# Turning softmax probabilities by a transposing DMA instead of by TensorE, in a graph-network kernel

## Chip, cores and metric

One Trainium2 chip, all 8 of its cores. Each core computes 2 of the 16 graphs of the batch, and the cores don't talk to each other. The metric is device time in microseconds of the slowest core for one launch.

## What is computed

`x` is 16 graphs x 512 nodes x 256 features in float32, `adj` is 16 x 512 x 512. Four blocks follow one another, each behind a layer norm and a ReLU, each added to its input:

```python
# block 0: attention of 8 heads of 32, masked by adj
attn = softmax(where(mask, q @ k.T / sqrt(32), -inf));  y0 = relu(attn @ v) @ Wo
# block 1: three layers of
s = leaky_relu(si[:, None] + sj[None, :] + b);  P = softmax(where(mask_self, s, -inf))
h = layernorm(x + P @ x);  x = layernorm(h + gelu(h @ W1 + b1) @ W2 + b2)
# block 2: one layer of
P = softmax(where(mask, (h @ A) @ h.T, -inf));  y2 = elu(P @ h)
# block 3: one layer of
P = softmax(where(mask, leaky_relu(ei[:, None] + ej[None, :]), -1e9));  y3 = elu(P @ Wh)
```

Blocks 1 to 3 hold five passes of the kind "make the 512x512 matrix P of a graph, then multiply it with 512x256 features". They are the place of the change.

## The kernel before, in words

Each core has two graphs, called stream 0 (A) and stream 1 (B). Float32 products are made from float16 pairs: each operand is an upper half (the value rounded to float16) and a lower half (what is left), and `mm3` (L427) issues three matmuls for one product: upper by upper, upper by lower, lower by upper.

The first part, block 0 (the "heads", L779, L1200, L1448), runs a hand-written loop of 98 steps (from `-ROW_LEAD` to `LAST_STEP`). Constants at L64 to L107 say at which step what is issued: `QUADS_AT` the groups of four row scores, `QK_0_AT`, `V_0_AT`, `QK_1_AT`, `V_1_AT` the projections, `MASKS_*` the making and turning of masks, `TURN_1_AT` the turned input of B, `TOP_AT` the row maxima, `SPREAD_AFTER` the last step of normalising. Its last 34 steps, from `FIRST_WOVEN` on, are woven with the later part.

The later part (blocks 1 to 3) is written once per stream and engine as a generator, `later(s)`, that yields at each of 181 steps. `ORDER` (L109) is a string of 396 digits: 0 runs the next step of A, 1 of B, 2 of the heads. Every engine runs its own part of every step in that order (`weave`, L317), so the string fixes each engine's queue; semaphores do the rest. A pass has these steps: `r` (scores and exponentials), `t` (12 steps of `tail`, below), `n` (normalising), `u` (turning the normalised rows for the next product), and then in block 1 `f` (22 steps of feed-forward: up, gelu, down). I write t1.5 for step 5 of the tail of the second layer.

The tail makes P @ x for four row tiles t of 128 rows. P lies in rows: `PR[:, s, t, :]` is 128 x 512 in float32. TensorE needs it turned, with the summed index on the partitions. Before the change:

- at step 2t TensorE transposes the four 128x128 blocks of tile t into a PSUM bank (L1026, banks P0 and P1 by turns);
- at step 2t ScalarE copies the bank to float16, the upper half (`PTH`, L1331);
- at step 2t+1 VectorE subtracts that from the bank and leaves the lower half (`PTL`, L1624), which frees the bank for tile t+2;
- at step 2t+5 TensorE multiplies: `weigh(t)` waits for the lower half and issues 12 matmuls of 256 columns (L1039, shown at L428 to L430) into G0 or G1;
- VectorE takes the sum of tile t at step 2t+6 (`aggregated`, L1631, or `elu_tiles`, L1743); for the fourth tile in the step n.0, where the row moments of the norm follow.

ScalarE makes the exponentials of tiles 2 and 3 in t.0 and t.2 (`exponential`, L1322); for block 2 all four come before (`dense`, L1378). SyncE's queue holds the loads: after the constants it has four 1 MB loads of late weights, each behind the splitting of the one before (L651 to L659), and at the end the output (L664).

Of the kernel before, what the change touches and what calls it, by code (L numbers as in the profile page):

```python
# [30 lines left out]
P = 128  # L31
# [7 lines left out]
L1N = 3  # L39
# [24 lines left out]
QUADS_AT = (0, 4, 8, 12, 14, 15, 20, 24, 27, 32)  # L64
# [9 lines left out]
TOP_AT = (-5, 10, 18, 35)  # L74
SPREAD_AFTER = (21, 21, 24, 22)
# [3 lines left out]
QK_0_AT = (-21, -14)  # L79
V_0_AT = (-9, -6)  # L80
# [3 lines left out]
NORM_1_AT = -9  # L84
TURN_1_AT = -3
# [4 lines left out]
MASKS_0_T_AT = -9  # L90
MASKS_1_AT = 7
# [17 lines left out]
ORDER = ("22222022202200022222002222202022220022002220200022021010111011101011011100110001",  # L109
         "10000001110001000010100111011110111011101111011011010000010101011010101010111101",  # L110
         "10010100100100010000000010000110110111100111111011101010110110000101011010100101",
         "01111101010110100001000000010000000101101011111101111011111101011001001000010000",
         "0010100000111011011110110111111111100100001010000101100011011101101011111111")


def build(nc, x, adj, Wq, Wk, Wv, Wo, attn_w, attn_b, W1, b1, W2, b2, g1, beta1, g2, beta2,
          L2W, L2b, L2attn, L3W, L3a, out):
    ctx = ExitStack()
    with ctx:
# [63 lines left out]
        PTH = arena[:, 11264:12288].bitcast(F16).rearrange("p (j n) -> p j n", j=NT)  # L183
        PTL = arena[:, 0:1024].bitcast(F16).rearrange("p (j n) -> p j n", j=NT)
# [3 lines left out]
        ZS = [Z, PR[:, 2, :, :]]  # L188
        SUMS, VALUES = (WL[:, W_UP + 2, 2 * N * i:2 * N * i + 2 * N].bitcast(F32) for i in range(2))
# [31 lines left out]
        def per_stream(name):  # L221
# [24 lines left out]
        leaky_ready, p_ready, pt_ps, pt_hi, pt_lo, agg_ps, rinv_ready = (  # L246
            per_stream(n) for n in ("leaky", "p", "pt", "pt_hi", "pt_lo", "agg", "rinv"))
# [151 lines left out]
        def idle(n):  # L399
            for _ in range(n):  # L400
                yield
# [176 lines left out]
        with nc.Block() as block:  # L578
            @block.sync
            def _(sp):  # L580
# [70 lines left out]
                sp.wait_ge(w_lo, LO_DONE[W_DOWN])  # L651
                sp.wait_ge(row_max, LAST_TILE)
                load_weight(W_UP + 1, 0, W1[1], loaded["up"])
                sp.wait_ge(w_lo, LO_DONE[W_UP + 1])
                load_weight(W_DOWN + 1, 0, W2[1], loaded["down"])
                sp.wait_ge(w_lo, LO_DONE[W_DOWN + 1])
                load_weight(W_UP + 2, 0, W1[2], loaded["up"])
                sp.wait_ge(w_lo, LO_DONE[W_UP + 2])
                load_weight(W_DOWN + 2, 0, W2[2], loaded["down"])  # L659
# [9 lines left out]
            def _(pool):  # L669
# [85 lines left out]
                def later(s):  # L755
                    norm(s, 1)
                    yield from idle(2)
                    for l in range(L1N):
                        yield from rank1(s, l)
                        yield from idle(len(tail_steps))  # L760
                        norm(s, 2 + 2 * l)
                        yield
                        yield from idle(1 + len(turn_steps))
                        yield from late_weights(s, l)
                        norm(s, 3 + 2 * l)
                        yield from idle(2)
# [8 lines left out]
            def _(pe):  # L775
# [243 lines left out]

                def tail(s, use):  # L1020
# [26 lines left out]
                    for i in range(NT + 2):  # L1047
                        if i < NT:
                            turned(i)
# [126 lines left out]
            def _(act):  # L1176
# [147 lines left out]

                def tail(s, use):
                    for i in range(len(tail_steps)):
                        t, odd = divmod(i, 2)
                        if t < NT and not odd:
                            act.wait_ge(pt_ps[s], NT * use + t + 1)
                            free.wait(f"PTH{t}")  # L1330
                            nc.scalar.activation(PTH[:, t, :], PB[t % 2][:, :], ACT.Copy).then_inc(pt_hi[s], 1)  # L1331
                            free.by(f"PTH{t}", (agg_ps[s], NT * use + t + 1))
# [96 lines left out]
            def _(dve):  # L1429
# [184 lines left out]

                def tail(s, use, taken):
                    if use == 0:
                        dve.wait_ge(w_lo, LO_DONE[W_DOWN])
                    for i in range(NT + 2):
# [3 lines left out]
                        if i < NT:  # L1622
                            dve.wait_ge(pt_hi[s], NT * use + i + 1)
                            v.tensor_tensor(PTL[:, i, :], PB[i % 2][:, :], PTH[:, i, :], ALU.subtract)\  # L1624
                                .then_inc(pt_lo[s], 1)
# [228 lines left out]
```

## Time and profile before

| | us |
|---|---|
| median of 3 runs (454.07 to 455.47) | 454.79 |
| the profiled execution | 454.92 |
| its span on the slowest core (core 2) | 453.4 |
| spans of the eight cores | 448.5 to 453.4 |
| TensorE busy | 384.7 (85%) |
| VectorE busy | 314.7 (69%) |
| ScalarE busy | 253.9 (56%) |
| POOL busy | 84.5 (19%) |

The profile is one execution on the slowest core. Matmuls are pipelined, so the durations of single matmuls overlap; in the chain of waits a piece has only the time that it added. "Issue" in that chain is time in which the engine waited for nothing that the profile shows.

### The profile page before, as it was taken

The numbers are of one execution on the slowest core, as the hardware profiler recorded it, in microseconds if no ns is written. First come the engines' busy times: TensorE is split into PE (matmuls) and PEld (weight loads), VectorE is DVE, ScalarE is ACT, GpSimd is POOL, SyncE is SP. The second block draws the span as 40 slices with busy tenths as digits, with TensorE's granted clock in tenths as the row PEclk, the third lists the DMA queues.
The fourth block names the chain that finished last, engine by engine and source line by source line (L and its number), as shares of the span: only waits on it lengthen the run. The fifth ranks groups of instructions, "written<-read, shape, count | busy, mean of one in ns | idle before, by whom it ended". The sixth has DMA issues, their size and how long they took to land.

```text
span 453.4 us, 7606 instructions; the slowest of 8 cores (448.5 to 453.4 us)
## 1 busy us (share of the span) xinstructions
PE 384.7 (85%) x2666; PEld 245.8 (54%) x2666; DVE 314.7 (69%) x913; ACT 253.9 (56%) x464; POOL 84.5 (19%) x112
## 2 busy tenths in 40 slices
PE   5888999999897299989598999958998995999675
PEld 4443242364246267646476656647665672757664
DVE  5797864627427855685998668599538568779767
ACT  2334456544961673536676554748555545475875
POOL 3210240433200342500323400023100101010000
PEclk9888999999999589999889999969999999799699
DMA  7357869562000045030003000000000000000002
GB/s 211 116 135 180 252 117 265 67 172 95 0 1 2 0 47 140 5 90 0 1 2 47 1 0 2 0 1 2 1 0 1 1 1 1 1 0 2 1 1 93
DMA packets 22660, 23.33 MB, mean 51 GB/s; under 512 B 7120, under 2 KB 18528, under 8 KB 22368
## 3 DMA queue, kind: packets, MB, share of 16 engines
q1 hardware_dynamic: 18288, 19.57, 15.5%
q0 software_dynamic: 4208, 3.28, 5.2%
q8 instruction: 21, 0.34, 0.3%
q14 instruction: 15, 0.12, 0.1%
q10 hardware_dynamic: 128, 0.02, 0.0%
HBM read 22.96 MB, written 3.15 MB: 58 GB/s over the span
## 4 chain that ended last, share of the span: by engine, by line
PE 61%; DVE 15%; ACT 12%; issue 9%; DMA 2%; POOL 0%; SPq 0%; ACTq 0%; DVEq 0%
PE Y L865 5%; PE Y L428 5%; PE Y L430 5%; PE U L428 5%; PE Y L429 5%; PE U L430 5%; PE U L429 5%; PE U L801 3%; PE G L428 3%; PE P L1026 3%; PE G L429 3%; PE G L430 3%; PE U L803 2%; DVE arena L1697 2%; PE U L440 2%
## 5 line engine op out<-in xcount | busy, mean ns | idle before, releaser
L1677 DVE TENSOR_TENSOR arena<-g_full,arena 128x512 f16<-128x512 f32 x48 | 34.7, 722 | 55.4 <-ACT g_full L1356 52.4
L1356 ACT ACTIVATE arena<-U,b_col 128x512 f16<-128x512 f32 x48 | 33.0, 687 | 63.2 <-issue 32.7
L1219 ACT ACTIVATE arena<-U 128x512 f32<-128x512 f32 x64 | 36.0, 596 | 36.0 <-PE U L803 35.4
L415 POOL TENSOR_TENSOR rstd<-ve,minus_half 128x4 f32<-128x4 f32 x20 | 20.7, 1035 | 179.6 <-DVE mean_neg L545 179.6
L428 PE MATMUL Y<-weights_hi,arena 128*128 128x256 f16 x192 | 52.3, 273 | 1.8 <-ACT arena L1356 1.7
L430 PE MATMUL Y<-weights_hi,arena 128*128 128x256 f16 x192 | 52.3, 273 | 0.0
L429 PE MATMUL Y<-weights_lo,arena 128*128 128x256 f16 x192 | 52.3, 273 | 0.0
L1026 PE MATMUL P<-ident,probs 128*128 128x128 f32 x160 | 29.3, 322 | 25.0 <-DVE arena L1624 16.2
L428 PE MATMUL G<-arena 128*128 128x256 f16 x160 | 46.9, 293 | 3.4 <-DVE arena L1720 1.7
L429 PE MATMUL G<-arena 128*128 128x256 f16 x160 | 46.5, 291 | 0.0
L430 PE MATMUL G<-arena 128*128 128x256 f16 x160 | 46.3, 290 | 0.0
L428 PE MATMUL U<-hT_hi,weights_hi 128*128 128x512 f16 x112 | 42.8, 382 | 3.3 <-DVE hT_lo L1445 2.8
L430 PE MATMUL U<-hT_hi,weights_lo 128*128 128x512 f16 x112 | 43.0, 384 | 0.0
L429 PE MATMUL U<-hT_lo,weights_hi 128*128 128x512 f16 x112 | 42.9, 383 | 0.0
L1026 PEld LDWEIGHTS P<-ident,probs 128*128 128x128 f32 x160 | 22.0, 166 | 30.5 <-issue 21.4
L1624 DVE TENSOR_TENSOR arena<-P,arena 128x512 f16<-128x512 f32 x40 | 27.0, 685 | 12.9 <-ACT arena L1331 12.8
L1331 ACT ACTIVATE arena<-P 128x512 f16<-128x512 f32 x40 | 23.4, 588 | 18.8 <-PE P L1026 18.7
L1356 ACT ACTIVATE g_full<-U,b_col 128x512 f32<-128x512 f32 x48 | 32.6, 679 | 0.0
L682 POOL TENSOR_TENSOR weights_lo<-arena,weights_hi 128x512 f16<-128x512 f32 x20 | 25.0, 1276 | 35.5 <-DMA arena<-in_L_gnn_W 21.9
L729 POOL TENSOR_TENSOR arena<-arena 128x256 f16<-128x256 f32 x24 | 15.5, 678 | 77.2 <-DVE less_top L1607 77.2
L803 PE MATMUL U<-probs,ident_bf 128*128 128x512 bf16 x64 | 24.6, 384 | 0.0
L428 PEld LDWEIGHTS Y<-weights_hi,arena 128*128 128x128 f16 x192 | 18.7, 98 | 8.4 <-ACT arena L1356 2.5
(265 smaller groups left out, 903.8 us busy)
## 6 DMA issues: line engine op xcount, KB each, us to landing
arena<-in_L_gnn_W SPq DMA_DIRECT2D x5, 1024.0 KB, 7.1
weights_hi<-in_L_gnn_W POOLq DMA_DIRECT2D x6, 512.0 KB, 9.2
qk_parts<-arena SPq DMA_DIRECT2D x8, 256.0 KB, 5.5
arena<-qk_parts SPq DMA_DIRECT2D x12, 128.0 KB, 3.6
x<-in_x SPq DMA_DIRECT2D x2, 512.0 KB, 8.0
z<-in_adj SPq DMA_DIRECT2D x1, 1024.0 KB, 9.8
probs<-in_adj SPq DMA_DIRECT2D x1, 1024.0 KB, 6.3
mask_self<-in_L_gnn_W SPq DMA_DIRECT2D x1, 1024.0 KB, 14.1
```

Source lines behind the costliest of these rows:

```text
L428: nc.tensor.matmul(dst, ah, bh, start=start, stop=False, skip_group_check=True)
L429: nc.tensor.matmul(dst, ah, bl, start=False, stop=False, skip_group_check=True)
L430: return nc.tensor.matmul(dst, al, bh, start=False, stop=stop, skip_group_check=True)
L682: nc.gpsimd.tensor_tensor(lo, src, hi, ALU.subtract).then_inc(w_lo, 1)
L803: nc.tensor.matmul(bank[:, :], ident_bf[:, :], MASK_T[s][:, j, :], start=False, stop=True, skip_group_check=True).then_inc(sT_ps, 1)
L865: last = nc.tensor.matmul(bank[DK * q:DK * q + DK, :], w, PT[:, (HG * n + q) % (2 * HG), :], start=(j == 0), stop=(j == NT - 1))
L1026: last = nc.tensor.transpose(PB[t % 2][:, j * P:j * P + P], PR[:, s, t, j * P:j * P + P], ident[:, :])
L1219: nc.scalar.activation(PT[:, i % (2 * HG), :], U[i % 2][:, :], ACT.Exp, scale=SCALE)\
L1331: nc.scalar.activation(PTH[:, t, :], PB[t % 2][:, :], ACT.Copy).then_inc(pt_hi[s], 1)
L1356: nc.scalar.activation(dst, U[c % 2][:, :], ACT.Gelu, bias=b1_col[:, l, c:c + 1]).then_inc(g_ready[s], 1)
L1624: v.tensor_tensor(PTL[:, i, :], PB[i % 2][:, :], PTH[:, i, :], ALU.subtract)\
L1677: v.tensor_tensor(GL[:, c % 2, :], G32[:, c % 2, :], GH[:, c % 2, :], ALU.subtract)\
```

## The change

P is split into its two float16 halves in rows, before it is turned: ScalarE copies `PR` to `PHL[s][t][:, 0:N]` (`upper_p`), VectorE subtracts (`lower_p`). The halves of a tile lie side by side over the raw scores in `ZS`, 128 partitions x 1024 float16. SyncE then issues one `dma_start_transpose` a tile (`turn_p`), which writes the eight turned blocks to `PT2[t]`, and TensorE waits for that DMA. TensorE's transposes and their two PSUM banks go. SyncE gets a woven part of its own; three of the four late loads move into it. The order string and some step constants of the heads are redrawn:

```diff
-QUADS_AT = (0, 4, 8, 12, 14, 15, 20, 24, 27, 32)
+QUADS_AT = (0, 4, 10, 12, 14, 15, 20, 25, 27, 32)
...
-TOP_AT = (-5, 10, 18, 35)
-SPREAD_AFTER = (21, 21, 24, 22)
-QK_0_AT = (-21, -14)
-V_0_AT = (-9, -6)
+TOP_AT = (-6, 10, 18, 35)
+SPREAD_AFTER = (21, 21, 24, 19)
+QK_0_AT = (-21, -19)
+V_0_AT = (-8, -9)
...
-NORM_1_AT = -9
-TURN_1_AT = -3
+NORM_1_AT = -11
+TURN_1_AT = -6
...
-MASKS_0_T_AT = -9
-MASKS_1_AT = 7
+MASKS_0_T_AT = -12
+MASKS_1_AT = 9
...
-        PTH = arena[:, 11264:12288].bitcast(F16).rearrange("p (j n) -> p j n", j=NT)
-        PTL = arena[:, 0:1024].bitcast(F16).rearrange("p (j n) -> p j n", j=NT)
+        PT2 = [arena[:, c:c + 512].bitcast(F16).rearrange("p (e n) -> p e n", e=2) for c in (11264, 11776, 0, 512)]
...
+        PHL = [[z[:, t, :].bitcast(F16) for t in range(NT)] for z in ZS]
...
+                def turn_p(s, use, t):
+
+                    sp.wait_ge(p_lo[s], NT * use + t + 1)
+                    free.wait(f"PT{t}")
+                    sp.dma_start_transpose(PT2[t].rearrange("p e (j n) -> p (e j) n", j=NT), PHL[s][t])\
+                      .then_inc(turned_in[t], 16)
+                    free.by(f"PT{t}", (agg_ps[s], NT * use + t + 1))
+
+                def tail(s, use):
+                    for i in range(len(tail_steps)):
+                        if i % 2 and i < 2 * NT:
+                            turn_p(s, use, i // 2)
+                        yield
+
+                def late_weights(s, l):
+                    for i in range(len(forward_steps)):
+                        if (s, l, i) == (0, 0, 10):
+                            sp.wait_ge(w_lo, LO_DONE[W_DOWN + 1])
+                            load_weight(W_UP + 2, 0, W1[2], loaded["up"])
+                        if (s, l, i) == (0, 1, 0):
+                            sp.wait_ge(w_lo, LO_DONE[W_UP + 2])
+                            load_weight(W_DOWN + 2, 0, W2[2], loaded["down"])
+                        yield
...
                 def tail(s, use):
-                    def turned(t):
-
-                        pe.wait_ge(p_ready[s], NT * use + t + 1)
-                        free.wait(f"P{t % 2}")
-                        for j in range(NT):
-                            last = nc.tensor.transpose(PB[t % 2][:, j * P:j * P + P], PR[:, s, t, j * P:j * P + P],
-                                                       ident[:, :])
-                        last.then_inc(pt_ps[s], 1)
-                        free.by(f"P{t % 2}", (pt_lo[s], NT * use + t + 1))
...
-                        pe.wait_ge(pt_lo[s], NT * use + t + 1)
+                        turns_used[t] += 1
+                        pe.wait_ge(turned_in[t], 16 * turns_used[t])
...
-                            last = mm3(GB[t % 2][:, 0:D], PTH[:, t, c], PTL[:, t, c],
+                            last = mm3(GB[t % 2][:, 0:D], PT2[t][:, 0, c], PT2[t][:, 1, c],
...
+                def upper_p(s, use, t):
+
+                    act.wait_ge(p_ready[s], NT * use + t + 1)
+                    nc.scalar.activation(PHL[s][t][:, 0:N], PR[:, s, t, :], ACT.Copy).then_inc(p_hi[s], 1)
...
+                def lower_p(s, use, t):
+
+                    dve.wait_ge(p_hi[s], NT * use + t + 1)
+                    v.tensor_tensor(PHL[s][t][:, N:2 * N], PR[:, s, t, :], PHL[s][t][:, 0:N], ALU.subtract)\
+                        .then_inc(p_lo[s], 1)
```

What the new string does around the tail of the second layer, read out of the two `ORDER`s (steps of A and B in the order in which every engine takes them):

```text
before  A t1.0 t1.1 t1.2 t1.3 t1.4 | B r1.0 | A t1.5 | B r1.1 | A t1.6 | B r1.2 | A t1.7 | B r1.3 r1.4 | A t1.8
        B r1.5 | A t1.9 | B t1.0 | A t1.10 | B t1.1 | A t1.11 | B t1.2 | A n1.0 | B t1.3 t1.4 t1.5 t1.6 | A n1.1
after   A t1.0 | B f0.20 | A t1.1 | B f0.21 | A t1.2 t1.3 t1.4 | B r1.0 r1.1 | A t1.5 t1.6 | B r1.2 r1.3 r1.4 r1.5 t1.0
        A t1.7 | B t1.1 | A t1.8 t1.9 t1.10 t1.11 | B t1.2 t1.3 t1.4 t1.5 | A n1.0 | B t1.6 | A n1.1
```

In the third layer the new order likewise puts n2.0 of A after t2.5 of B. In B's tail of block 2 the steps t3.4 to t3.9 now stand ahead of, and around, A's turned input u9.0, where before that input came after t3.2. In A's tail of block 3 the sum of t4.5 stands ahead of B's `wh`, as before.

## Rows read from the trace of the kernel before

**Rows 1.** The chain that ended last, whole span, by line (beginning of the list).

```profile
by line: issue 9.1%; PE Y L865 5.2%; PE Y L428 5.1%; PE Y L430 4.8%; PE U L428 4.8%; PE Y L429 4.8%; PE U L430 4.5%; PE U L429 4.5%; PE U L801 3.1%; PE G L428 2.9%; PE P L1026 2.9%; PE G L429 2.8%; PE G L430 2.8%; PE U L803 2.4%; DVE arena 
```

**Rows 2.** Groups of instructions by line and shape: busy us, mean ns, idle before.

```profile
L1026 PE MATMUL P<-ident,probs 128*128 128x128 f32 x160 | 29.3, 322 | 25.0 <-DVE arena L1624 16.2 <-DVE small L1596 5.1 <-ACT probs L1322 3.6
...
L1624 DVE TENSOR_TENSOR arena<-P,arena 128x512 f16<-128x512 f32 x40 | 27.0, 685 | 12.9 <-ACT arena L1331 12.8
...
L1331 ACT ACTIVATE arena<-P 128x512 f16<-128x512 f32 x40 | 23.4, 588 | 18.8 <-PE P L1026 18.7
...
L1677 DVE TENSOR_TENSOR arena<-g_full,arena 128x512 f16<-128x512 f32 x48 | 34.7, 722 | 55.4 <-ACT g_full L1356 52.4 <-PE Y L430 3.0
...
L1314 ACT ACTIVATE probs<-probs,small 128x512 f32<-128x512 f32 x16 | 10.6, 714 | 3.6 <-DVE small L1596 3.6
```

**Rows 3.** Stretches of 6 us: busy PE, PEld, DVE, ACT, POOL; PEclk, DMA, GB/s.

```profile
222.00:228.00 6.00, 3.16 (x15) 2.52 (x16) 5.88 (x22) 2.07 (x4) 0.00 (x0) 0.67 0.00 0
...
246.00:252.00 6.00, 6.00 (x46) 4.38 (x44) 5.51 (x9) 2.40 (x5) 4.98 (x4) 1.00 0.03 4
```

**Rows 4.** DMA issues on SyncE's queue: KB each, median us to landing.

```profile
qk_parts<-arena SPq DMA_DIRECT2D x8, 256.0 KB, 5.5
arena<-qk_parts SPq DMA_DIRECT2D x12, 128.0 KB, 3.6
...
out<-x SPq DMA_DIRECT2D x4, 256.0 KB, 2.1
```

**Rows 5.** The line that makes the masks: duration min/median/max, first and last start.

```profile
L523 DVE TENSOR_SCALAR mask<-probs x1: 2048/2048/2048, 51.6 to 51.6; 128x2048 bf16<-128x2048 int32 x1
```

**Rows 6.** The chain in time, A's and B's first tails: start, us, what.

```profile
127.64 0.44 PE P L1026 x4
...
159.79 1.71 PE P L1026 x8
...
163.55 0.21 PE U L428
```

**Rows 7.** VectorE in time, A's first turned input: start, us, operation.

```profile
160.81 1.48 DVE L1445 SCALAR_TENSOR_TENSOR hT_lo<-tT,b_col,hT_hi 128x512 f16<-128x512 f32 x2 [0.18 <-ACT hT_hi L1195]
```

**Rows 8.** The chain in time around the tails of the second layer.

```profile
235.81 0.47 DVE arena L1635
...
237.42 0.07 DVE mean_neg L545
...
238.23 0.64 PE P L1026 x4
...
243.68 0.38 PE U L428
```

**Rows 9.** ScalarE in time, B's fourth exponential of the second layer.

```profile
236.32 0.72 ACT L1322 ACTIVATE probs<-probs,less_top 128x512 f32<-128x512 f32 x1
```

**Rows 10.** The chain in time in blocks 2 and 3.

```profile
385.18 1.08 PE P L1026 x4
...
415.52 0.24 PE P L428
...
423.05 1.12 PE P L1026 x4
```

**Rows 11.** TensorE in time: A's last turned input, and B's scores of block 3.

```profile
407.14 1.09 PE L440 MATMUL U<-ident,y 128*128 128x128 f32 x8 [0.57 <-DVE y L553]
...
429.37 0.17 PE L428 MATMUL P<-wa_hi,hT_hi 128*128 128x1 f16 x1
```

**Rows 12.** ScalarE in time: B's exponential in block 2, A's copy and B's exponential in block 3.

```profile
406.47 0.72 ACT L1378 ACTIVATE probs<-probs,nmin 128x512 f32<-128x512 f32 x1
...
424.83 0.57 ACT L1331 ACTIVATE arena<-P 128x512 f16<-128x512 f32 x1
...
442.10 0.72 ACT L1322 ACTIVATE probs<-probs,less_top 128x512 f32<-128x512 f32 x1
```

**Rows 13.** VectorE in time: the last scaling of a weighted sum.

```profile
448.94 0.48 DVE L1754 TENSOR_SCALAR arena<-G,rinv 128x256 f32<-128x256 f32 x1
```

More of the change, by code:

```diff
@@ L105 @@
 QUERY_UNIT = 16.0
[L109 to L113, printed above, removed]
+ORDER = ("20222222020220022222022020022022222022022000020222021011011011101101010101011000",
+         "01010001001101000011000111011111101101101111000111010100011001111101000011110101",
+         "00110011100100000000000010100001101111101110111011100111110100010011000110110101",
+         "01110110100100000010110000000100110000101101111011110111111110100010000100001001",
+         "0001100001101101111110111101101110011000001001001010111011100111001111101111")
 def build(nc, x, adj, Wq, Wk, Wv, Wo, attn_w, attn_b, W1, b1, W2, b2, g1, beta1, g2, beta2,
@@ L245, in build @@
         halves_done = per_stream("halves")
-        leaky_ready, p_ready, pt_ps, pt_hi, pt_lo, agg_ps, rinv_ready = (
-            per_stream(n) for n in ("leaky", "p", "pt", "pt_hi", "pt_lo", "agg", "rinv"))
+        leaky_ready, p_ready, p_hi, p_lo, agg_ps, rinv_ready = (
+            per_stream(n) for n in ("leaky", "p", "p_hi", "p_lo", "agg", "rinv"))
+        turned_in = [sem(f"turned{t}") for t in range(NT)]
         xn_ready, xhi_ready, xlo_ready, src_ready, seed_ps = (
@@ L650, in _ @@
                 sp.dma_start(beta2_bc[:, :, :], bcast(beta2)).then_inc(g2_ready, 16)
[L651 to L658, printed above, removed]
@@ L659, in _, with heads @@
-                load_weight(W_DOWN + 2, 0, W2[2], loaded["down"])
+                free = Reader(sp)
+                def heads():
+                    yield from idle(LAST_STEP - FIRST_WOVEN)
+                def turn_p(s, use, t):
[4 more added lines that the diff above has]
+                    free.by(f"PT{t}", (agg_ps[s], NT * use + t + 1))
@@ new lines, in later @@
+                def later(s):
+                    yield from idle(2)
+                    if s == 0:
+                        sp.wait_ge(w_lo, LO_DONE[W_DOWN])
+                        sp.wait_ge(row_max, LAST_TILE)
+                        load_weight(W_UP + 1, 0, W1[1], loaded["up"])
+                    for l in range(L1N):
+                        yield from idle(len(rank1_steps))
+                        yield from tail(s, l)
+                        if (s, l) == (0, 0):
+                            sp.wait_ge(w_lo, LO_DONE[W_UP + 1])
+                            load_weight(W_DOWN + 1, 0, W2[1], loaded["down"])
+                        yield from idle(2 + len(turn_steps))
+                        yield from late_weights(s, l)
+                    yield from idle(2 + len(turn_steps) + len(dense_steps))
+                    yield from tail(s, USE_L2)
+                    yield from idle(len(elu_steps) + 2 + len(turn_steps) + len(wh_steps) + len(product_steps))
+                    yield from tail(s, USE_L3)
+                    yield from idle(len(elu_steps))
@@ L661, in _ @@
+                weave(later, heads)
                 for s in range(STREAMS):
@@ L765, in later @@
                         norm(s, 3 + 2 * l)
-                        yield from idle(2)
                     norm(s, 8)
@@ L1018, in product_scores @@
                     free.by("P1", (small_done[s], SMALL * L1N + 1))
+                turns_used = [0] * NT
                 def tail(s, use):
[L1021 to L1029 removed]
                     def weigh(t):
@@ L1047, in tail @@
                     for i in range(NT + 2):
-                        if i < NT:
-                            turned(i)
                         yield
@@ L1328, in tail @@
                         if t < NT and not odd:
[L1329 to L1332, printed above, removed]
+                            upper_p(s, use, t)
                         if t < 2 and not odd and use != USE_L2:
@@ L1622, in tail @@
                         if i < NT:
-                            dve.wait_ge(pt_hi[s], NT * use + i + 1)
-                            v.tensor_tensor(PTL[:, i, :], PB[i % 2][:, :], PTH[:, i, :], ALU.subtract)\
-                                .then_inc(pt_lo[s], 1)
+                            lower_p(s, use, i)
                         if i == 2:
```

## The prediction

> **What bounds the kernel now.** I read the chain that ended last first, grouped by line, because a busy engine is not yet a limit: the transposes of the probabilities (L1026, on TensorE) hold 2.9% of it [rows 1], which is 13.1 us of the 453.4 us span. That is the most that taking them off TensorE can return by itself. Then the groups by shape [rows 2]: 160 transposes, and beside them the two vector steps of each of the 40 row tiles, an upper half cut by ScalarE (L1331) and a lower half by VectorE (L1624). Then the span in stretches of 6 us, to see who sets the pace where a tile is turned [rows 3]. In 246 to 252 one stream is in its feed-forward and TensorE is busy 6.00 of 6.00 us; no tile is turned there. In 222 to 228, where both streams are at their softmax, TensorE is busy 3.16 us at a mean granted clock of 0.67 (partly at the lower of its two levels, 1.2 GHz, as it stands idle in between), and VectorE 5.88. So most turns lie where TensorE has idle time and VectorE has none; what counts there is how soon the next feed-forward can start, which is a latency. I call stream 0 A and stream 1 B, and the attention passes (three of the graph layers, then two more) tails 0 to 4.
>
> **The price of the new path.** Removed: 160 loads and 160 matmuls on TensorE. Changed: the upper half is now read from SBUF. L1331 takes 588 ns from PSUM, an activation of this shape between SBUF tiles 714 ns [rows 2]; I take 650, between these, so 2.5 us more in all on ScalarE (0 to 5.0). The lower half goes from 685 ns to the 722 ns of L1677, which has the same form from SBUF [rows 2]: 1.5 us in all on VectorE. Both are mostly beside other work; the exceptions are in the sum. Added: 40 transposing DMAs of 256 KB, one a tile, each waiting on SyncE for the lower half and, for its buffer, on the weighted sum that last read it. No row shows a transposing DMA. The nearest are [rows 4]: 256 KB from SBUF, plain and alone on its queue, lands 2.1 us after issue; 128 KB that changes partitions and lands in SBUF, 3.6; 256 KB with other loads on the queues, 5.5. I call this time T, take 2.9 us (halfway between the plain transfer of the same bytes and the one that also ends in SBUF on other partitions), and keep 2.1 and 5.5 as ends. The Trainium skill, DMA: Bandwidth & Descriptors, section Latency and other measured facts, gives some 2 us fixed and 261 GB/s for one transposing kernel, which would make T 3.0 us, an estimate, and the sum about 0.5 us longer.
>
> **Heads.** The moved constants of the head part (queries, values, masks, the turn of B, the maxima, the four-row groups) issue the same instructions in other steps. The row search keeps VectorE as it was, and mask 1 takes 2.0 us there from 51.6 us on [rows 5], in a part where TensorE does other scores. I cost these at 0, between -1 and +1 (an estimate: half of that mask pass); the cover is TensorE's queue of scores, and if it is gone the mask pass stands bare.
>
> **The tails, place by place** (T = 2.9).
> A, tail 0: one piece of 0.44 us of turns is on the chain [rows 6]; the first lower half now has nine head steps before its weighted sum, so T is hidden. -0.4.
> B, tail 0: eight transposes, 1.71 us, stand before A's first feed-forward matmul at 163.55 [rows 6]; but A's last lower half of the input is done only at 160.81 + 1.48 = 162.3 [rows 7]. So at most 1.3 us come back, and TensorE still runs at its lower clock there: -1.2.
> A, tail 1: before, the fourth tile's sum (235.81) and the moments (to 237.5) are on VectorE ahead of the second and third lower halves of B; then one turn of B (0.64) and its copy precede A's normalising, and the feed-forward starts at 243.68 [rows 8]. In the new order A's step n1.0, which holds that sum and the moments, comes after t1.5 of B, so behind three lower halves of B. B's fourth exponential ends at 236.32 + 0.72 = 237.0 [rows 9] with two of A's copies among the four; now two of B's stand there and the third follows: 237.0 + 0.65 + 0.72 = 238.4. From there to the end of the moments the trace takes 1.7 us (235.81 to 237.5): 240.1, 2.6 late, less the 0.64 of the turn that is gone. T itself is covered by B's work up to about 4 us; at 5.5 it adds 2. So +2.0 (1.9 to 4.1). What is late next is the whole feed-forward pair of A and B behind it, which is bound by TensorE and can't catch up.
> A, tail 2: the same steps in the same order (n2.0 after t2.5 of B): +2.0 (1.9 to 4.1).
> A, tail 3: the turn at 385.18 takes 1.08 [rows 10] and the first weighted sum follows. The DMA takes its place and starts when the turn did: 2.9 - 1.1 = +1.8, less one more turn of 0.9 between two sums that goes: +0.9 (0 to 3.5).
> B, tail 3: B's first two weighted sums now stand on TensorE ahead of A's last transposed input, which before ran at 407.14 [rows 11]. B's last exponential ends at 406.47 + 0.72 [rows 12]; its first upper half then ends at 407.8, the lower at 408.5, the DMA at 411.4. A sum is twelve matmuls of 256 columns, each half of the 0.21 us of one with 512 [rows 6]: 1.3 us, 2.6 at the lower clock level. Two of them, partly at the lower, end at 414.7, A's transposed input at 415.6, its two halves some 2 us later, and A's scores start at 417.6 against 415.52 [rows 10]: +2.1 (0.8 to 4.5).
> A and B, tail 4: a turn of 1.12 us at 423.05 goes [rows 10], but B's scores, which open at 429.37 [rows 11], stand behind A's first weighted sum. Its upper half ends at 424.83 + 0.57 [rows 12], its lower 0.7 later, the DMA at 429.0, the sum (between 1.3 and 2.6) at 430.9: +1.5 (0.7 to 4). At the very end the last exponential (to 442.8 [rows 12]) goes straight on to its halves: 444.2, the DMA 447.1, the sum 448.4, with the last scaling at 448.94 before [rows 13]: -0.5, and eight copies that ScalarE makes back to back there cost up to 0.12 each: +1.0 (0 to 3 at T = 5.5). Together +2.0.
> The late weights: SyncE now issues three of its 1 MB loads behind turns, the last one behind B's turns of tail 1, that is while A's feed-forward from 243.68 on still runs; they are the next layer's weights, so 0. Each turn also costs SyncE an issue, and SyncE waits there for nothing that it held up before but these loads.
>
> **Sum:** -0.4 - 1.2 + 2.0 + 2.0 + 0.9 + 2.1 + 2.0 = +7.4. The execution shown took 454.92 us (span 453.4 and 1.5 around it), 0.1 over the median of 454.79, so 462.3. With T = 2.1 and the low ends the sum is about +3.5, 458; with T = 5.5 and the high ones about +21, 476.
>
> **The rivals.** First, *the landing is hidden and the turns are a gain*. For it: nine, six and more foreign steps now lie between a lower half and its sum in several tails, and SyncE's queue is empty after the loads. If T is 2.1 and hidden at three of the five places where it could show (tails 1 to 4), and B's lower halves don't hold A back, the 13.1 us [rows 1] come back less two landings and the 2.5 us of dearer copies: -6.4, about 448.5. It decides where VectorE has room before A's moments; against it stands 5.88 of 6 us [rows 3]. Second, *no change*: T near 2.1 and the two +2.0 near 0, so that -1.6 meets what is left of tails 3 and 4 at their low ends, +1.5: 455. Third, *the queue is the bound*: DMAs that turn go one after another on SyncE's queue, none begun before the last has landed. At 5.5 us [rows 4] the four of a tail take 22 us in place of about 12 in my walk (T = 2.9 after the last of four lower halves that come over some 9 us): 10 more at each of five places (A's tails 1 to 4 and B's last) is +50, 505. It decides from about 3 us of queue time a DMA on. For it: no row shows such DMAs overlapping. Against: twelve plain ones of 128 KB, issued six together, land in 3.6 us [rows 4], so plain ones do overlap. The Trainium skill, VectorE: DVE Perf Modes, section The three transpose paths, speaks against the change in this way: 390 ns on TensorE against 1309 ns by DMA for one 128x128 block, with the advice to use TensorE where PSUM will do; eight blocks in turn would be 10.5 us a DMA, an estimate. No row here can show it. That the change doesn't do what it says (a slow strided copy in place of a turning one) is within this third case.
>
> **How the numbers follow.** Forecast, slower by a few us for latency: 0.50. Hidden and faster: 0.30. No change: 0.09. Queue-bound: 0.11. A measurement of this kernel can tell about 0.3%, 1.4 us, from no change. So faster 0.30, same 0.09, slower 0.61. The range must reach into the first rival, so it begins at 447, under its 448.5; above it ends at the sum with T = 5.5, 476. It leaves out the queue-bound case and what lies under the first rival's figure. The forecast's own range is 458 to 476.
>
> **What would show it.** In the new profile: no L1026; 40 DMA issues of 256 KB on SyncE with their landing time, which is T; in the chain, DMA pieces in front of weighted sums (G L428) in tails 1 to 4; the start of A's second feed-forward near 244 (243.68 less the 1.6 of tail 0, plus 2.0), and of the third 2 us later again; the waits of TensorE for a DMA near 388, 410 and 429. The prediction is wrong if T is under 2 us or the starts of A's feed-forward come no later than now, and also if the queue's own waits show DMAs standing behind each other for tens of us.

## The result and the profile after

The changed kernel takes 486.66 us (median of 4 runs) against 454.56 for the kernel before beside it: ratio 1.0691, 95% interval 1.0656 to 1.0727. It is slower by 32 us; the forecast was +7.4. Medians here and below are of all runs, while ratios leave out executions in a slower state, in which one die's cores show a lower clock: one of the 4 here (531.66 us; the median of the others is 486.44), one of 4 in run 12 and one of 10 in run 5. The profiled execution took 486.88 us, its span 485.2 on core 7 (477.8 to 485.2 over the cores); TensorE is busy 78% of it.

No transposes of the probabilities are left [rows 1], and the landings have taken their place in the chain that ended last, by engine:

```profile
PE 54%; DVE 18%; ACT 10%; DMA 9%; issue 6%; POOL 1%; SPq 0%; ACTq 0%; DVEq 0%; POOLq 0%
```

DMA's 9% are 44 us of the span: 35.0 in eight landings of turned tiles, the rest in two DMAs ahead of the tails. The line that issues the DMAs (duration on SyncE min/median/max in ns, first and last start), who waited for it, and the time from issue to landing:

```profile
L662 SPq DMA_TRANSPOSE arena<-z x20: 1216/1217/1592, 127.0 to 457.1; - x20
L662 SPq DMA_TRANSPOSE arena<-probs x20: 1216/1218/1843, 160.0 to 476.1; - x20
...
  PE G L429: 39.2, 16
...
DMA to landing us min/median/max: 3.0/3.1/8.8
```

So T is 3.1 us, close to the 2.9 of the forecast; but two landings took 7.4 and 8.8, and TensorE stood 39.2 us waiting for landings at 16 weighted sums. The changed vector steps are as priced: the upper half (L1361) 616 ns, the lower half (L1653) 726 on average, where the forecast took 650 and 722.

In stretches of 6 us around the second layer's softmax, with the columns of [rows 3]:

```profile
222.00:228.00 6.00, 0.05 (x1) 0.00 (x0) 5.71 (x23) 4.73 (x11) 3.96 (x5) 0.68 0.22 44
228.00:234.00 6.00, 4.88 (x27) 3.42 (x28) 5.72 (x22) 1.58 (x2) 0.00 (x0) 0.50 0.23 46
```

VectorE is as full as before; TensorE, which had 3.16 us of work in 222 to 228, has none there, and then works a whole stretch at the lower of its two clock levels.

The chain in time at the end of tail 1 (start, us, what), where [rows 8] had the turn of 0.64 us and A's feed-forward at 243.68:

```profile
245.46 0.17 DVE mean_neg L546
...
247.41 0.61 DVE probs L1653
248.04 8.83 DMA arena<-probs
257.00 0.27 PE G L429
258.50 0.43 PE U L429
```

That is the 8.8 us landing. It is B's fourth; A's feed-forward matmuls (PE U) stand behind B's sum (PE G) in TensorE's queue. Beside it ran a casting load of GpSimd (a DMA that writes float32 weights as float16) and a 1 MB load of SyncE; each queue in time:

```profile
247.23 0.95 POOL L718 DMA_DIRECT2D weights_hi<-in_L_gnn_W  x1
```

```profile
249.31 1.26 SPq L594 DMA_DIRECT2D arena<-in_L_gnn_W  x1
```

The chain in time in tails 3 and 4, answering to [rows 10]:

```profile
400.71 0.63 DVE z L1653 x2
401.34 3.25 DMA arena<-z
404.73 0.37 PE G L429
...
407.48 0.50 DVE arena L1790
...
408.35 0.69 DVE z L1653
409.06 3.05 DMA arena<-z
...
426.96 3.22 DMA arena<-probs
...
468.58 3.09 DMA arena<-probs
...
474.57 0.49 DVE arena L1793
...
475.43 0.69 DVE probs L1653
476.14 3.07 DMA arena<-probs
```

Five landings lie on the chain here, and in A's tail 3 and B's tail 4 two of them in series: on VectorE the fourth lower half (L1653) is queued behind the taking of the first sum (L1790, L1793), and the first sum waits for the first landing. So the chain goes: landing, sum, taking, lower half, landing. Run 12 asks how much of that this queue costs.

**Where the time went.** For each kernel I read seven points on every core (B's first L1731, A's first and last L1391, and the takings of sums; lines of the changed kernel), took the median over the eight cores, and subtracted the kernel before; by the slowest core's span the sum is 31.7. The columns come from two of the experiments below, which take the turns away in either order: the old order without any turn; what the new order adds without any turn; what the landings add to that.

```text
us later than before, by stage                    forecast  measured | no turn,   new     landings
                                                                     | old order  order
tail 0 to the end of B's 1st feed-forward           -1.6      +4.6   |  +1.2     +1.6     +1.8
to the start of A's 2nd feed-forward                +2.0      +3.8   |  +0.5     +2.9     +0.4
to A's last gelu in it                               0        +2.4   |   0       +0.5     +1.9
to B's last gelu of the 3rd                         +2.0      +2.7   |  +0.2     +2.9     -0.4
to A's fourth sum of tail 3 (L1790)                 +0.9      +4.7   |  +1.4     +1.4     +1.8
to A's first sum of tail 4 (L1793)                  +3.6      +7.7   |  -0.5     +2.6     +5.6
to the end                                          +0.5      +4.4   |  +0.1     +0.6     +3.7
sum                                                 +7.4     +30.3   |  +2.9    +12.5    +14.9
```

### The profile page after: what moved, and what is told of

It is laid out like the page before. It is cut to its first block, busy times and chain, and to the rows that moved or that the text cites. A ratio compares the mean times of both kernels' runs of the same rounds, so it can differ in the third digit from the quotient of the medians.

```text
span 485.2 us, 7285 instructions; the slowest of 8 cores (477.8 to 485.2 us)
## 1 busy us (share of the span) xinstructions
PE 377.2 (78%) x2506; PEld 228.3 (47%) x2506; DVE 317.0 (65%) x913; ACT 256.1 (53%) x464; POOL 88.2 (18%) x112
## 4 chain that ended last, share of the span: by engine, by line
PE 54%; DVE 18%; ACT 10%; DMA 9%; issue 6%; POOL 1%; SPq 0%; ACTq 0%; DVEq 0%; POOLq 0%
DMA arena<-probs 5%; PE U L429 5%; PE Y L429 4%; PE U L430 4%; PE U L431 4%; PE Y L907 4%; PE Y L431 4%; PE Y L430 4%; PE G L429 3%; PE G L431 3%; PE G L430 3%; PE U L843 2%; DVE arena L1736 2%; DMA arena<-z 2%; PE U L845 2%
## 5 line engine op out<-in xcount | busy, mean ns | idle before, releaser
L429 PE MATMUL G<-arena 128*128 128x256 f16 x160 | 50.8, 318 | 41.8 <-DMA arena<-probs 20.5
L1716 DVE TENSOR_TENSOR arena<-g_full,arena 128x512 f16<-128x512 f32 x48 | 34.3, 716 | 61.4 <-ACT g_full L1391 59.8
L1391 ACT ACTIVATE arena<-U,b_col 128x512 f16<-128x512 f32 x48 | 33.0, 687 | 72.4 <-issue 41.1
L430 PE MATMUL G<-arena 128*128 128x256 f16 x160 | 51.1, 319 | 0.0
L431 PE MATMUL G<-arena 128*128 128x256 f16 x160 | 50.7, 317 | 0.0
L429 PEld LDWEIGHTS G<-arena 128*128 128x128 f16 x160 | 18.1, 113 | 52.8 <-issue 42.1
L1391 ACT ACTIVATE g_full<-U,b_col 128x512 f32<-128x512 f32 x48 | 32.5, 678 | 0.0
L772 POOL TENSOR_TENSOR arena<-arena 128x256 f16<-128x256 f32 x24 | 17.2, 748 | 77.9 <-DVE less_top L1642 77.9
L1355 ACT ACTIVATE probs<-probs,less_top 128x512 f32<-128x512 f32 x32 | 22.7, 709 | 0.0
L441 PE MATMUL U<-ident,y 128*128 128x128 f32 x80 | 12.4, 296 | 12.8 <-ACT y L503 11.0
L430 PEld LDWEIGHTS Y<-weights_lo,arena 128*128 128x128 f16 x192 | 18.8, 98 | 4.8
```

What stands on the lines that cost most here:

```text
L429: nc.tensor.matmul(dst, ah, bh, start=start, stop=False, skip_group_check=True)
L430: nc.tensor.matmul(dst, ah, bl, start=False, stop=False, skip_group_check=True)
L431: return nc.tensor.matmul(dst, al, bh, start=False, stop=stop, skip_group_check=True)
L772: last = nc.gpsimd.tensor_tensor(XL[s][:, t, :], XN[s][:, t, :], XH[s][:, t, :], ALU.subtract)
L1355: nc.scalar.activation(PR[:, s, t, :], PR[:, s, t, :], ACT.Exp, bias=less_top[:, s, t:t + 1], accum_out=RSUM[:, s, 0, t:t + 1]).then_inc(p ...
L1391: nc.scalar.activation(dst, U[c % 2][:, :], ACT.Gelu, bias=b1_col[:, l, c:c + 1]).then_inc(g_ready[s], 1)
```

## The experiments

All are run against the kernel before on the same chip; the bracket is the 95% interval of the ratio. Beside them the changed kernel has 1.0691.

**1. The old order with the DMAs.**

```diff
-QUADS_AT = (0, 4, 10, 12, 14, 15, 20, 25, 27, 32)
+QUADS_AT = (0, 4, 8, 12, 14, 15, 20, 24, 27, 32)
...
-ORDER = ("20222222020220022222022020022022222022022000020222021011011011101101010101011000",
+ORDER = ("22222022202200022222002222202022220022002220200022021010111011101011011100110001",
```

> The changed kernel with the step order and the head constants of the kernel before; the turns stay transposing DMAs. Theory L (the landings cost it: each weighted sum now stands a DMA later, 3.1 us alone and 7 to 9 beside weight transfers, and TensorE's queue makes the other stream wait too): the old order leaves fewer steps between a lower half and its sum, so more of each landing is bare; slower than the changed kernel's 486.7, 490 to 510. Rival O (the redrawn order costs it, because it puts B's sums on TensorE ahead of A's feed-forward and of A's turned inputs): most of the 32 us comes back, 455 to 465.

499.39 us, 1.0989 [1.0943, 1.1035]. Theory L's: the new order is better than the old one for these DMAs, by 13 us.

**2. No turn, new order.** The DMAs go, and TensorE reads the rows:

```diff
-                        pe.wait_ge(turned_in[t], 16 * turns_used[t])
+                        pe.wait_ge(p_lo[s], NT * use + t + 1)
...
-                            last = mm3(GB[t % 2][:, 0:D], PT2[t][:, 0, c], PT2[t][:, 1, c],
+                            last = mm3(GB[t % 2][:, 0:D], PHL[s][t][:, c], PHL[s][t][:, N + j * P:N + j * P + P],
```

> The changed kernel with the 40 transposing DMAs left out: TensorE reads the two halves as rows, as soon as the lower half is written, so the sums are over the wrong index; all else stays, the new order too. It shows the change with a landing time of zero. Theory L: the 32 us come back but for what the order costs, 452 to 462; the start of A's second feed-forward goes from 253.0 to about 243 to 246. Rival O: at least half of the loss stays, 470 or more. Rival C (TensorE loses its clock because the transposes that kept it busy are gone): they are gone here too, so the loss stays, 475 or more, with the mean granted clock still near 0.91.

469.97 us, 1.0339 [1.0291, 1.0386]. Above what L expected, at the border of what O did, and not C's: 16.7 us of the loss are landings (486.66 - 469.97), but half of the loss is there with a landing time of zero.

**4. No turn, old order.** Both edits above.

> The kernel of the old order, with the 40 DMAs left out as well (sums over the wrong index): beside the kernel before, only TensorE's turns and their PSUM are gone. Both theories: at or under the kernel before, 440 to 453; how far under is the most that taking the turns off TensorE could give. With the run without DMAs in the new order it gives the price of the new order by itself: theory L expects the two within 6 us of each other, rival O 15 or more apart.

456.85 us, 1.0067 [1.0042, 1.0092]. Outside both expectations, and the finding of the study: with all turns gone, at no price in DMAs, the kernel isn't faster but 2.8 us slower than with TensorE's turns (456.85 - 454.02 on the same chip): in the old order their removal had no gain to give. The new order costs 13.1 us by itself (469.97 - 456.85), between what L and O expected, and saves on landings: 16.7 us of them against 42.5 in the old order (499.39 - 456.85). So L and O each hold about half. The chain in time of this run at A's first turned input (L441) shows what the missing turns do:

```profile
158.32 1.82 issue
160.13 0.37 PE G L429
...
162.64 0.21 PE G L431
162.85 0.43 PE U L429
163.28 0.38 PE U L430
```

Where [rows 6] has eight transposes in 1.71 us, TensorE now stands idle for 1.82 us (issue: the profile shows nothing that it waits for; the first lower half was written by 157.67), and then the sum takes 2.7 us (160.13 to 162.85), its twelve matmuls 0.21 us apart: the lower clock level (at the higher one 0.11, and 1.5 in all). Of the 40 sums 4 take over 2.2 us in the kernel before, 11 in this one.

**5. Idle turns.** The run above, with the 160 transposes put back in their places and read by nobody.

```diff
+                        if i < NT:
+                            pe.wait_ge(p_ready[s], NT * use + i + 1)
+                            free.wait(f"P{i % 2}")
+                            for j in range(NT):
+                                nc.tensor.transpose(PB[i % 2][:, j * P:j * P + P], PR[:, s, i, j * P:j * P + P], ident[:, :])
```

> The kernel of the old order without DMAs once more (sums over the wrong index), with TensorE's 160 transposes put back where they were, but read by nobody: idle work. Theory W (the turns cost TensorE nothing because they fill its waits and hold its granted clock up; without them 11 sums in place of 4 run at the lower level, 2.7 in place of 1.5 us): not slower than the same kernel without them, 450 to 457, with 4 to 6 sums at the lower level. Rival B (TensorE's time is what is short): the transposes cost up to their 13 us on the chain again, 462 to 470.

451.99 us, 0.9952 [0.9931, 0.9974]. Theory W's. The same 160 transposes as a group of the profile (busy us, mean ns):

```profile
L1084 PE MATMUL P<-ident,probs 128*128 128x128 f32 x160 | 26.0, 299 | 15.2 <-ACT probs L1357 9.0
```

26 us of idle work make the kernel 4.9 us faster; sums over 2.2 us fall from 11 to 2. Runs 4 and 5 differ in nothing else, so it is the missing work that costs the 4.9. With the turns still made but off the data's path the kernel is 2.1 us faster than the kernel before (454.10 - 451.99); that is what taking them off that path is worth here.

**3. The late weights moved** from A's feed-forwards into B's.

```diff
-                        if (s, l, i) == (0, 1, 0):
+                        if (s, l, i) == (1, 1, 0):
                             sp.wait_ge(w_lo, LO_DONE[W_UP + 2])
...
-                        for blk, at in ((W_DOWN + 1, (0, 0, 6)), (W_UP + 2, (0, 0, 16)), (W_DOWN + 2, (0, 1, 8))):
+                        for blk, at in ((W_DOWN + 1, (1, 0, 4)), (W_UP + 2, (1, 0, 16)), (W_DOWN + 2, (1, 1, 8))):
```

> The changed kernel with the three late weight loads of SyncE (two of them) and the three casting loads of GpSimd moved into B's feed-forward, where no tile is turned; the results are the same. Theory L: B's turns of tails 0 and 1 land in about 3.1 us in place of 7.4 and 8.8; the 5.9 us between A's second start and its last gelu come back and 3 to 5 of the 5.3 in tail 0: 474 to 479. Rival Q (a landing is long there because the queue of SyncE is behind, not because of the other transfers): landings stay at 7 to 9, 485 to 488.

485.16 us, 1.0699 [1.0656, 1.0742]: the time is rival Q's, its mechanism is not, as the longest landing fell from 8.8 to 5.0. By the medians over the cores 2.5 us are back in tail 0 and 2.0 in A's second feed-forward. They are spent in B's feed-forwards, where the loads now are: the first got 3.5 longer, the second 1.6. In the first, GpSimd's splitting of the weights now runs (GpSimd in time):

```profile
198.65 4.94 POOL L725 TENSOR_TENSOR weights_lo<-arena,weights_hi 128x512 f16<-128x512 f32 x4 [5.06 <-DMA weights_hi<-in_L_gnn_W]
```

and VectorE, in time, beside it and after it:

```profile
200.05 0.89 DVE L545 TENSOR_SCALAR ve<-mv 128x4 f32<-128x4 f32 x1
200.93 1.65 DVE L1716 TENSOR_TENSOR arena<-g_full,arena 128x512 f16<-128x512 f32 x1
206.17 0.69 DVE L1716 TENSOR_TENSOR arena<-g_full,arena 128x512 f16<-128x512 f32 x1
```

The same instruction takes 1.65 us beside GpSimd's and 0.69 alone; over the eight cores 8 of its 384 executions take over 1 us, all of them beside a splitting, and the others 0.69. The Trainium skill, GPSIMD Engine Reference, section 1. Specifications, has GpSimd's SBUF interfaces shared with VectorE, with contention where VectorE reads two SBUF inputs; L1716 does, and the trace agrees. The two slowed instructions shown make up 1.7 of the 3.5 us; the rest is not separated.

**10. Few weights.** Three late loads cut to 8 partitions, two of three casting loads to 32.

```diff
+                    if blk in LATE[1:]:
+                        return sp.dma_start(SLOT[blk][0:8, 0:n], W[0:8, :]).then_inc(done, 16)
```

> The changed kernel with three late 1 MB loads cut to 8 of 128 partitions' worth and two of the three casting loads to 32 (the later layers' weights are then wrong); GpSimd's work on them stays where it was. If other transfers make landings long: no landing over 4 us in tails 0 and 1, and the 4 to 5 us that the moved weights gave back there come back without their price, 480 to 484. Rival (long ones come from SyncE's queue or from GpSimd): some stay at 7 or more, 485 to 488.

481.78 us, 1.0613 [1.0575, 1.0651], in the range of the first expectation; the longest landing is 6.5 us, so its "none over 4" is a miss: one casting load was left. The late weights' transfers cost the changed kernel 3.5 us by the ratios, 4.9 by the medians (486.66 - 481.78).

**7. A plain DMA** of the same bytes.

```diff
-                    sp.dma_start_transpose(PT2[t].rearrange("p e (j n) -> p (e j) n", j=NT), PHL[s][t])\
+                    sp.dma_start(PT2[t].rearrange("p e n -> p (e n)"), PHL[s][t])\
```

> The changed kernel with a plain DMA of the same 256 KB in the place of each transposing one (the tiles arrive untransposed, so the sums are over the wrong index). If the loss is the hop through a DMA queue itself: landing 2.0 to 2.5 us, 479 to 484. If it is the transposition (its load on the 16 DMA engines, where it meets the weight transfers): landing near 2.0 with no 7 us ones, and 470 to 476, near the run without DMAs.

481.22 us, 1.0599 [1.0571, 1.0628]: the hop's range. Its time to landing:

```profile
DMA to landing us min/median/max: 2.3/2.3/7.4
```

So 2.3 of the 3.1 us are the hop, 0.8 the transposing, and a plain DMA too takes 7.4 beside the weights. At the points above the 0.8 us less give 5.4 back after block 1 (16.8 to 11.4 us): more than the five landings on the chain there would give back at 0.8 each (4.0). A plain DMA also holds SyncE for 0.46 us in place of 1.22, which may be the rest; no run separates the two.

**11. Two DMAs a tile**, the upper half first.

```diff
+                    for e in range(2):
+                        if e:
+                            sp.wait_ge(p_lo[s], NT * use + t + 1)
+                        sp.dma_start_transpose(PT2[t][:, e, :].rearrange("p (j n) -> p j n", j=NT),
+                                               PHL[s][t][:, e * N:e * N + N]).then_inc(turned_in[t], 16)
```

> The changed kernel (results the same) with two transposing DMAs of 128 KB a tile: the upper half goes as soon as ScalarE has written it, the lower half after VectorE. If the landing time goes with the bytes: the second lands in 2.4 to 2.7 us, and with some six bare landings on the chain 2 to 4 us come back, 482 to 485. If it is fixed: about 3.0 again, and SyncE's second issue (1.2 us) is added where landings follow each other, 486 to 492.

489.06 us, 1.0763 [1.0715, 1.0811]. 80 DMAs, the line of those on one of the two tensors and the landing of all:

```profile
L665 SPq DMA_TRANSPOSE arena<-probs x40: 1173/1234/2582, 160.2 to 479.4; - x40
...
DMA to landing us min/median/max: 2.4/2.5/8.7
```

Half the bytes land in 2.5 us, as the first case said; the time is the second case's. Each issue holds SyncE for 1.2 us at half the size too, but that this took more than the 0.6 gave is not shown: at the points above, the last two passes come out even (16.4 us against 16.8), and the loss lies in block 1, where landings beside the weights take up to 8.7.

**9. Rows in the last two passes.** As run 2, in tails 3 and 4 only.

```diff
-                        if i % 2 and i < 2 * NT:
+                        if i % 2 and i < 2 * NT and use < USE_L2:
                             turn_p(s, use, i // 2)
```

> The changed kernel with the DMAs of tails 0 to 2 only; in tails 3 and 4 TensorE reads the untransposed halves, so those sums are over the wrong index. By the milestones of the earlier runs, where landings stand on the chain: if 11 of the 15 us that all landings cost lie in the last two passes, this takes 11 us off the changed kernel, 473 to 478. Rival (they lie in the first three passes and the end is only carried along): 483 or more.

479.20 us, 1.0561 [1.0514, 1.0607]: 7.5 us less, between the two expectations; at the median of the cores' spans 10.4 (480.05 to 469.65), where the table has 11.1 for the landings of these stages.

**12. The fourth lower half early.**

```diff
                     for i in range(NT + 2):
+                        if i == 3:
+                            lower_p(s, use, 3)
                         if i >= 3:
                             taken(i - 3)
                         yield
-                        if i < NT:
+                        if i < 3:
                             lower_p(s, use, i)
```

> The changed kernel (results the same) with one step moved on VectorE in every pass: the fourth lower half ahead of the taking of the first sum, not behind it. Theory S (two landings stand in series in a pass: first lower half, landing, first sum, its taking, fourth lower half, landing, fourth sum; in the trace the two DMAs of A's tail 3 are issued 7.7 us apart and those of B's tail 4 7.6): the fourth landing no longer waits for the first, 3 to 4.5 us less in each of the last two passes, 477 to 481, with under 5 us between the two issues. Rival (the fourth tile waits for ScalarE's upper halves or for the DMA before it): 484 to 487.

481.34 us, 1.0602 [1.0535, 1.0668]: 4.0 us back by the ratios, whose intervals just overlap, against the 6 to 9 of theory S; at the points above 2.9, of which 2.3 in the last two passes (16.8 to 14.5). The second landings are gone from the chain: around A's tail 3 it has one DMA now,

```profile
399.15 3.23 DMA arena<-z
```

but the two issues are still 6.8 us apart there and 6.0 in B's tail 4, as ScalarE's fourth upper half is late too (404.58 in A's tail 3): "under 5" is a miss. So the queue on VectorE is not the only thing that holds the fourth tile. In the changed kernel, ScalarE in time in A's tail 3:

```profile
405.78 1.09 ACT L503 ACTIVATE y<-x,shift,rstd 128x256 f32<-128x256 f32 x2 [7.20 <-POOL shift L422]
406.78 0.61 ACT L1361 ACTIVATE z<-probs 128x512 f16<-128x512 f32 x1
```

The fourth upper half stands on ScalarE behind a normalising of B that waited 7.20 us for GpSimd, and ends at 407.39. VectorE begins the lower half at 408.35, so the first sum held it for under 1 us there.

**6. The waits filled** with idle matmuls in the changed kernel.

```diff
+                        for _ in range(fill):
+                            nc.tensor.matmul(GB[t % 2][:, D:2 * D], wblk(WH, W_TAIL, 1, 0, 0, P), WH[:, W_TAIL, 0:D],
+                                             start=True, stop=True)
```

> The changed kernel (results the same) with 8 to 70 idle matmuls of 256 columns on TensorE ahead of ten weighted sums that waited for 1.2 us or more, sized to the wait that the trace shows. Theory W, where the clock is part of the loss: the sums, turns and scores behind those waits run at the higher level; of the 12 sums at the lower level 7 or more are gone, and 5 to 12 us with them: 474 to 481. Rival L (only the landings themselves cost): 485 to 490.

486.08 us, 1.0702 [1.0679, 1.0726]: rival L's. Sums over 2.2 us fell from 12 to 3 and the mean granted clock of the cores rose from about 0.91 to 0.94, and nothing moved. TensorE in A's tail 3, the first matmul of the first and of the fourth sum, with the wait ahead of it:

```profile
404.90 0.27 PE L429 MATMUL G<-arena 128*128 128x256 f16 x1 [1.70 <-DMA arena<-z]
...
412.10 0.27 PE L429 MATMUL G<-arena 128*128 128x256 f16 x1 [2.11 <-DMA arena<-z]
```

The fourth sum starts at 412.10, in the changed kernel at 412.24: faster sums only wait longer for the next landing.

**13. Both of the last two**, with the fills sized anew and one ahead of B's last turned input.

```diff
-KEEP_WARM = {}
+KEEP_WARM = {("turn", 1, 9): 26}
```

> The kernel with the early fourth lower half, with idle matmuls on TensorE ahead of the sums that wait, as before sized to the waits of its own trace, and ahead of B's last turned input (results the same). Theory W2 (the lower clock level costs time too, but only where the next landing isn't the thing that comes last, so it did not show while two landings stood in series): 3 to 6 us under the kernel without the idle matmuls, 475 to 478.5. Rival (the lower level is never on the chain here, landings set it everywhere): 480 to 483.

480.72 us, 1.0523 [1.0465, 1.0580], on a chip where the kernel before took 457.11. The ratio is lower than in run 12 by 0.0079, which is 3.6 us of 454, but the intervals overlap, and the median of the spans is only 0.8 us less. Whether the clock has a share of the loss here, and how large, stays open.

**8. The kernel before with its waits filled**: the same idle matmuls of 512 columns, 9 to 20 of them, ahead of a turn in A's tails 1 to 4 and B's tail 0.

```diff
+                FILL = {(0, 1, 1): 20, (0, 2, 1): 20, (0, 3, 1): 9, (0, 4, 0): 13, (1, 0, 0): 19}
...
                     for i in range(NT + 2):
+                        idle_work(FILL.get((s, use, i), 0))
                         if i < NT:
                             turned(i)
```

> The kernel before (results the same) with 9 to 20 idle matmuls of 512 columns at five places where TensorE stands idle for 2.9 to 5.3 us ahead of a turn. Theory W: the clock does not fall there, and what follows (turns, first sums) takes 1 to 2 us less at each place: 445 to 452. Rival: nothing on the chain depends on it, or the idle matmuls are in the way: 454 to 458.

451.23 us, 0.9947 [0.9926, 0.9969]. Theory W's, and the fastest kernel of the study that computes the whole result. The stretch that [rows 3] shows at a clock of 0.67:

```profile
222.00:228.00 6.00, 4.72 (x31) 2.93 (x29) 5.86 (x22) 2.85 (x7) 1.66 (x3) 1.00 0.00 0
```

The clock holds its higher level. The gain is small; VectorE, busy 5.86 of 6 us, leaves little room in this stretch.

## Why the prediction was wrong

The direction came out as the likeliest case had it, but only in part for its reason: of the 30.3 us in the table 14.9 are landings, 12.5 come with the new order and 2.9 from the missing turns alone. The size is off by 24 us, and 486.66 lies above the range. By its steps:

- **T** (2.9): 3.1, right for a DMA by itself. The estimate from the Trainium skill, DMA: Bandwidth & Descriptors, Latency and other measured facts, 3.0, fits the trace as well, and by the same figures 2.5 for half the bytes, as run 11 has it. The upper end of 5.5 was too low for the landings beside the weights (7.4 and 8.8).
- **"A, tail 0: -0.4" and "B, tail 0: -1.2"** failed: +4.6. A turn that goes was booked as time that comes back. Runs 4 and 5 show in its place that TensorE stands idle at this point anyway and then runs the sum at the lower level: +1.2 without the turns, -0.6 with idle ones. Of the rest +1.6 is the order, +1.8 landings.
- **"A, tail 1: +2.0" and "A, tail 2: +2.0"**: the size holds, 2.9 each with no DMA at all (run 2 less run 4) and within the bounds (1.9 to 4.1); the path holds in part, so the size is partly luck. A's moments do wait for B's work on VectorE, but not for the three lower halves. VectorE in time at A's moments in the changed kernel:

```profile
241.65 1.27 DVE L1653 TENSOR_TENSOR probs<-probs 128x512 f16<-128x512 f32 x2
...
243.93 0.48 DVE L1674 SCALAR_TENSOR_TENSOR arena<-G,rinv,arena 128x256 f32<-128x256 f32 x1 [0.92 <-PE G L431]
```

  B's third lower half is done at 242.92; the moments wait for A's own fourth sum. In the new order its lower half (t1.7) stands behind all of B's row scores (to r1.5) and starts at 237.26; a landing of 3.06 us and a sum of 2.8 at the lower level follow. In run 2, with no landing, the moments wait 0.50 us for that sum.
- **"The late weights: 0"** failed: the argument asked when the weights are needed, not what their transfers do to a landing beside them. Run 10 shows 3.5 to 4.9 us for them, and run 7 that the transposing isn't needed for it: a plain DMA takes 7.4 there.
- **"A, tail 3: the DMA takes its place ... 2.9 - 1.1 = +1.8"**, and the sums for B's tail 3 and tail 4, failed, and they are the largest miss: 5.0 forecast, 16.8 measured. One landing was counted for each pass, and in A's tail 3 turns of 1.1 and 0.9 us as time that comes back. In place of that, landings cost 11.1 us here (run 9, which has none in these passes, gives back 10.4): the chain has five, in A's tail 3 and B's tail 4 two in series, as the fourth lower half follows the taking of the first sum on VectorE. Run 12 undoes that tie and gets 2.3 us back, so it is a part only; the fourth tile is late by ScalarE's queue too, and which wait makes up the rest stays open. The order adds 4.6 here, and the missing turns give back nothing but cost 1.0 (run 4).
- **Heads: 0**, between -1 and +1: just outside. A's first sum is taken 2.4 us later in the changed kernel; with no turns the new constants and order bring 1.2 us to A's first feed-forward (run 2 less run 4), which stand in the order's +1.6.
- **The rivals.** *Hidden and a gain* could not happen at any T in either order: runs 2 and 4 have T = 0, and both are slower. A third order was not run. *The queue is the bound* is refuted as a mechanism, though 505 was nearer: in A's tail 3 two DMAs are issued 1.3 us apart (401.34 and 402.65), and the second lands 1.2 us after the first; the median landing is 3.1. The Trainium skill's VectorE: DVE Perf Modes, The three transpose paths, would have eight blocks in turn take 10.5 us by the estimate; the trace has 3.1. The Trainium skill's advice on the same page, section Rules for kernel authors, to transpose on TensorE where a PSUM destination will do, holds in this case.

## What to carry to other kernels

Before an operation goes to a path with latency, follow one tile to the next through every in-order queue and count how often the latency stands in series; here two of them stood in series in two passes. Look at every queue that the producer stands in: freeing it on one engine left it held on another. Ask of the engine that is relieved whether it was waiting at that point: work in a wait may cost nothing, and it can hold up the clock for what follows. To find the most that such a change can give, run it with the operation left out in the old order, first.

## What the runs showed of the hardware

- Idle work on TensorE made a kernel faster: 160 unread transposes by 4.9 us (run 5 against run 4), 81 idle matmuls by 2.9 us (run 8; ratio 0.9947). Where the next landing came last, idle matmuls changed nothing (run 6).
- A transposing DMA holds SyncE for 1.2 us at 256 KB and at 128 KB (run 11); a plain one of 256 KB for 0.46 (run 7).
- From SBUF to SBUF, 256 KB land in 3.1 us transposed and 2.3 plain, 128 KB transposed in 2.5. Beside a casting load of GpSimd, 256 KB took up to 8.8 us transposed in the changed kernel, 10.2 in run 6, and 7.4 plain.
- A VectorE subtraction of 128x512 takes 0.69 us alone and 1.65 beside a GpSimd subtraction (run 3).
